# Attention sums kept in PSUM until their norm, the relation bias put down late, one more subtraction on TensorE, and new orders on every engine

**Profile.** One profiled execution on the slowest core, in us unless ns is written; L12 is line 12 of the kernel. 1 busy time (PEld: TensorE's weight loads), 2 busy tenths in 40 slices (PEclk: granted clock), 3 DMA queues, 4 the chain that ended last, 5 costly groups with the idle time before them and its releaser, 6 DMA issues.

```text
span 133.6 us, 3070 instructions; the slowest of 8 cores (130.7 to 133.6 us)
## 1 busy us (share of the span) xinstructions
PE 117.4 (88%) x1012; PEld 100.6 (75%) x1012; DVE 100.6 (75%) x392; ACT 91.3 (68%) x204; POOL 64.1 (48%) x126
## 2 busy tenths in 40 slices
PE   6939999986999498988999999999999999998650
PEld 6829987564685395766577799999999999997540
DVE  0279998877389999499999595645468874699992
ACT  3129999999669699997999862564642535761551
POOL 7700644699959996999994003010003300034261
PEclk9999999997799999999999999999999999999995
DMA  3999974111000000000000000000000000000013
GB/s 67 202 313 315 314 272 129 63 35 51 0 0 0 0 7 0 0 5 0 0 0 5 0 0 7 0 2 0 0 5 0 0 0 0 5 0 0 15 43 102
DMA packets 3759, 6.54 MB, mean 49 GB/s; under 512 B 416, under 2 KB 2592, under 8 KB 3616
## 3 DMA queue, kind: packets, MB, share of 16 engines
q1 hardware_dynamic: 3312, 5.96, 14.6%
q10 hardware_dynamic: 432, 0.39, 1.6%
HBM read 5.83 MB, written 0.52 MB: 48 GB/s over the span
## 4 chain that ended last, share of the span: by engine, by line
PE 60%; DVE 14%; ACT 14%; issue 6%; POOL 4%; POOLq 0%; DVEq 0%
ACT area L589 9%; DVE area L984 4%; PE bank_D L320 4%; PE bank_H L525 3%; PE bank_H L302 3%; ACT area L596 3%; POOL area L843 3%; DVE area L942 2%; DVE stat L925 2%; PE bank_D L415 2%; PE bank_F L415 2%; PE bank_F L424 2%; PE bank_F L416 2%; PE bank_D L416 2%; PE bank_D L424 2%
## 5 line engine op out<-in xcount | busy, mean ns | idle before, releaser
L855 POOL TENSOR_TENSOR stat<-stat,mhalf 128x2 f32<-128x2 f32 (+2 forms) x18 | 14.1, 786 | 37.2 <-DVE stat L932 30.7
L589 ACT ACTIVATE area<-area,he 128x256 f32<-128x256 f32 x64 | 26.9, 503 | 2.1 <-DVE small L984 2.0
L843 POOL TENSOR_SCALAR area<-area,small 128x256 f32<-128x256 f32 x40 | 19.9, 515 | 5.9 <-ACT area L589 3.5
L785 POOL TENSOR_TENSOR w_lo<-w_raw,w_hi 128x256 fp32r<-128x256 f32 x13 | 9.2, 745 | 0.1
L942 DVE TENSOR_SCALAR x<-area,stat 128x128 f32<-128x128 f32 x16 | 7.3, 498 | 0.6 <-POOL stat L855 0.6
L302 PE MATMUL bank_H<-cst,area 128*128 128x128 f32 x40 | 7.0, 281 | 0.8 <-ACT area L596 0.6
L302 PE MATMUL bank_B<-cst,area 128*128 128x128 f32 x28 | 5.0, 277 | 2.1 <-DVE small L984 1.9
L320 PE MATMUL bank_D<-area,he 128*32 128x256 f32 x64 | 4.9, 430 | 1.9 <-ACT area L596 1.9
L302 PEld LDWEIGHTS bank_H<-cst,area 128*128 128x128 f32 x40 | 4.8, 145 | 2.2 <-issue 1.9
L925 DVE BATCH_NORM_STATS2 stat<-area 128x6 f32<-128x128 f32 x24 | 5.9, 286 | 0.4
L596 ACT ACTIVATE area<-bank_H 128x512 f32<-128x512 f32 x10 | 6.0, 598 | 0.1
(11 more groups left out here) (418 smaller groups left out, 419.9 us busy)
## 6 DMA issues: line engine op xcount, KB each, us to landing
w_raw<-in_consts SPq DMA_DIRECT2D x1, 1664.0 KB, 13.4
adjT<-in_adjT SPq DMA_DIRECT2D x4, 256.0 KB, 3.0
adj<-in_adj SPq DMA_DIRECT2D x3, 256.0 KB, 6.8
cst<-in_consts SPq DMA_DIRECT2D x1, 697.0 KB, 8.9
x<-in_x SPq DMA_DIRECT2D x4, 128.0 KB, 9.0
out<-area SPq DMA_DIRECT2D x3, 128.0 KB, 1.7
xT<-in_xT ACTq DMA_DIRECT2D x2, 128.0 KB, 4.8
adj<-in_adj SPq DMA_DIRECT2D x2, 128.0 KB, 5.5
```

The lines of the kernel that those rows point to most:

```text
L589: last = act.activation(low[g][:, hp, t, h, :], sc[g][:, hp, t, h, :], ACT.Prelu, bias=he[g][:, t, at:at + 1], alpha=SLOPE)
L785: last = gp.tensor_tensor(w_lo[:, at:at + step], w_raw[:, at:at + step], w_hi[:, at:at + step].bitcast(F32), ALU.subtract)
L843: last = gp.tensor_scalar(low[g][:, hp, t, h, :], low[g][:, hp, t, h, :], 1.0, small[a][g][:, 2, at:at + 1], ALU.mult, ALU.add)
L855: last = gp.tensor_tensor(rstd, var, mhalf[:, 0:kinds * n].rearrange("p (k t) -> p k t", k=kinds), ALU.pow)
```

**Starting point.**

| what | before |
|---|---|
| time, median of 3 (lowest to highest) | 135.5 us (135.11 to 135.68) |
| the profiled execution's own time | 135.42 us |
| its span, slowest core (all cores) | 133.6 us (130.7 to 133.6) |
| busy: TensorE, VectorE, ScalarE, GpSimd | 117.4, 100.6, 91.3, 64.1 us |
| TensorE's granted clock over the span, cores of die 0 and die 1 (median) | 0.987 and 0.999 |

**Computes.**

```python
x = _layernorm(x + _L0(x, adj, ...))   # attention, 4 heads of 32: softmax over leaky(e_i + e_j), masked by adj
x = _layernorm(x + _L1(x, adj, ...))   # attention with an edge term, then leaky(x + agg + bias)
x = _layernorm(x + _L2(x, ...))        # 17-tap convolution, distance-weighted messages, a GRU cell
x = _layernorm(x + _L3(x, adj, ...))   # norm, adj @ (h W_rel) + b_rel + h W_root, relu
```

```python
# L0, the core of it (L1 has the same core)
e = e_i[:, :, :, None] + e_j[:, :, None, :]
e = jnp.where(e > 0, e, LRELU_SLOPE * e)
e = jnp.where(adj[:, None, :, :] > 0, e, NEG_INF)
attn = jax.nn.softmax(e, axis=-1)
out = jnp.einsum('bhnm,bhmd->bhnd', attn, h)
...
# L3
h = layer_norm(x, ln_gamma, ln_beta)
agg = jnp.einsum('bij,bjh->bih', adj, h)
conv = jnp.einsum('bkh,ho->bko', agg, W_rel) + b_rel + jnp.einsum('bkh,ho->bko', h, W_root)
return x + jax.nn.relu(conv)
```

**Modification.** One more entry of the table is "pe": graph 2 of the first attention layer has its maximum subtracted by 16 more accumulated transposes on TensorE, and its `shift` calls on GpSimd are gone. The division by the softmax sum, the residual sum and the input of the norm stay in the PSUM bank of the aggregate that was turned back, in place; the bank is given free by the norm instead of by the division. `bias_rel` moves from the first attention layer to the gates (graph 0) and to the place right before the last layer's products (graphs 1 to 3), so that the banks E, G, A and C serve other results until then. All four lists of calls are in a new order, with new bank names; the work on the second layer's last graph now stands behind the first convolutions, and the weights' split on ScalarE stands earlier.

```diff
-SUBTRACT = [["pe", "pe", "pool", "pool"],
+SUBTRACT = [["pe", "pe", "pe", "pool"],
             ["pe", "pool", "pool", "pool"]]
...
-        att, y01 = tiled(in_area(2 * N, N)), tiled(in_area(3 * N, N))
-        y1a, y1b = tiled(in_area(4 * N, N)), tiled(in_area(5 * N, N))
+        y1a = tiled(in_area(4 * N, N))
...
             def back01(a, g, name):
                 pe.wait_ge(sem(f"l{a}_agg"), g + 1)
-                dst = claim(name, f"o{a}", f"l{a}_att", g)
+                dst = claim(name, f"o{a}", f"l{a}_x", g)
...
-            aggregate(0, 1, name="H"); turn_scores(0, 3, 2, name="D"); bias_rel(0, name="E"); bias_rel(1, name="G")
-            bias_rel(2, name="A"); turn_scores(0, 1, 2, name="B"); bias_rel(3, name="C"); back01(0, 1, name="H")
...
-            turn_scores(1, 2, 0, name="D"); spread(1, 1, 2, name="B"); aggregate(1, 0, name="D"); turn_x1(3, name="B")
...
-            aggregate(1, 1, name="D"); spread(1, 1, 3, name="B"); turn_scores(1, 1, 2, name="H")
-            turn_scores(1, 0, 2, name="F"); back01(1, 1, name="D"); turn_x2(0, name="B"); aggregate(1, 2, name="F")
-            places(0, name="H"); back01(1, 2, name="F"); conv1(0, name="D"); turn_scores(1, 1, 3, name="B")
...
-            aggregate(1, 3, name="H"); conv1(1, name="B"); message(1, name="F"); gather(0, name="D")
-            back01(1, 3, name="F"); places(1, name="B"); fir_high('odd', 0, 5, 0, name="H")
...
-            gate_early(0, 1, name="D"); gate_low(2, 0); gate_high(0, 1); places(2, name="H")
...
-            gate_low(2, 1); fir_high('even', 5, 9, 1); fir_low('odd', 1); places(3, name="F"); fir_low('even', 1)
...
-            turn_h(1, name="B"); gate_early(1, 3, name="H"); back2(2, name="F"); gate_high(1, 3); convolve_root(0)
-            gate_low(1, 3); convolve_root(1); relate(0, name="D"); relate(1, name="H"); convolve3(0)
...
-            relate(2, name="B"); convolve3(2); turn_h(3, t=0, name="B"); turn_h(3, t=1, name="E")
-            relate(3, t=0, name="B"); convolve_root(3, t=0); convolve_root(3, t=1); relate(3, t=1, name="E")
...
+            aggregate(1, 0, name="A"); spread(1, 1, 2, name="B"); aggregate(0, 3, name="F"); back01(1, 0, name="B")
...
+            aggregate(1, 1, name="E"); turn_x2(0, name="B"); places(0, name="C"); message(0, name="G")
...
+            distances(0, name="D"); conv1(0, name="C"); aggregate(1, 2, name="E"); turn_x1(3, name="C")
...
+            spread(1, 0, 3, name="C"); conv1(1, name="B"); spread(1, 1, 3, name="D"); places(1, name="G")
+            message(1, name="H"); fir_high('odd', 0, 5, 0, name="B"); gate_early(1, 0, name="F")
...
+            aggregate(1, 3, name="D"); message(2, name="E"); places(2, name="A"); back01(1, 3, name="D")
...
+            bias_rel(0, name="C"); turn_x2(3, name="D"); gate_low(1, 0); gate_high(1, 1); gate_early(2, 1, name="A")
...
+            message(3, name="D"); state_new(3, name="H"); gate_low(2, 0); gate_low(2, 1); places(3, name="E")
...
+            back2(2, name="H"); gate_high(1, 3); gate_low(1, 3); turn_h(0, name="D"); turn_h(1, name="G")
+            bias_rel(1, name="A"); bias_rel(2, name="B"); bias_rel(3, name="E"); convolve_root(0); convolve_root(1)
+            back2(3, t=0, name="G"); relate(0, name="D"); back2(3, t=1, name="F"); relate(1, name="D"); convolve3(0)
+            turn_h(2, name="D"); convolve3(1); convolve_root(2); turn_h(3, t=0, name="D"); relate(2, name="H")
+            relate(3, t=0, name="D"); turn_h(3, t=1, name="C"); convolve3(2); relate(3, t=1, name="C")
...
-            exps(0, 2, 1); exps(0, 3, 1); leaky(0, 0, 2); exps(0, 2, 2); leaky(0, 0, 3); sums_out(0, 1); exps(0, 3, 2)
...
-            exps(0, 1, 2); leaky(0, 1, 3); exps(0, 0, 2); split_weights(); sums_out(0, 2); exps(0, 3, 3); copy_x1T(0)
...
+            copy_he(0, 3); leaky(0, 1, 1); exps(0, 0, 0); copy_weights(1); exps(0, 2, 0); exps(0, 3, 0); exps(0, 1, 0)
...
+            split_weights(); exps(0, 2, 1); exps(0, 3, 1); exps(0, 2, 2); exps(0, 3, 2); leaky(0, 0, 2); copy_x1T(0)
...
+            exps(1, 0, 3); copy_state(2); sums_out(1, 3); relu_message(2); distance_rows(2); first_conv(2)
...
-            margins(0); margins(1); margins(2); margins(3); set_up(); extend1(); shift(0, 1, 2); low_bias()
-            shift(0, 0, 2); root(0, 0); shift(0, 0, 3); shift(0, 1, 3); root(0, 1); add_bias1(0); split_weights(0, 4)
-            add_bias1(1); root(0, 2); split_weights(4, 7); split_weights(7, 10); add_bias1(2); split_weights(10, 13)
-            sum_weights(); root(0, 3); shift(1, 1, 1); shift(1, 0, 1); shift(1, 1, 2); shift(1, 0, 2); root(1, 0)
-            add_bias1(3); low_sums(); h1_zero(0); shift(1, 0, 3); shift(1, 1, 3); x2_bias(0); root(1, 1); h1_zero(1)
-            root(1, 2); h1_zero(2); x2_bias(1); h1_zero(3); root(1, 3); x2_bias(2); x2_bias(3); root(2, 0); root(2, 1)
+            margins(0); margins(1); margins(2); margins(3); extend1(); set_up(); low_bias(); root(0, 0)
+            split_weights(0, 4); add_bias1(0); split_weights(4, 7); shift(0, 1, 3); root(0, 1); split_weights(7, 10)
+            split_weights(10, 13); shift(0, 0, 3); root(0, 2); sum_weights(); add_bias1(1); add_bias1(2)
+            shift(1, 0, 1); shift(1, 1, 1); low_sums(); h1_zero(0); root(1, 0); shift(1, 1, 2); shift(1, 0, 2)
+            root(0, 3); x2_bias(0); h1_zero(1); root(1, 1); add_bias1(3); x2_bias(1); h1_zero(2); root(1, 2)
+            shift(1, 1, 3); x2_bias(2); shift(1, 0, 3); root(1, 3); h1_zero(3); x2_bias(3); root(2, 0); root(2, 1)
...
                 rden, o = small[a][g][:, 3, :], place[f"o{a}", g, None]
                 dve.wait_ge(sem(f"l{a}_o_full"), g + 1)
                 link(dve.reciprocal(rden, o[:, N:2 * N].rearrange("p (k d) -> p k d", d=DH)[:, :, 0]))
-                ins = dve.tensor_tensor(att[g].rearrange("p t (h d) -> p (t h) d", d=DH),
-                                        o[:, 0:N].rearrange("p (k d) -> p k d", d=DH),
-                                        rden.unsqueeze(2).broadcast_to([P, NT * HEADS, DH]), ALU.mult)
-                ins.then_inc(sem(f"l{a}_att"), 1)
-                dve.wait_ge(sem(f"l{a}_att"), g + 1)
+                by_head = o[:, 0:N].rearrange("p (k d) -> p k d", d=DH)
+                link(dve.tensor_tensor(by_head, by_head, rden.unsqueeze(2).broadcast_to([P, NT * HEADS, DH]), ALU.mult))
+                return tiles(o)
 
             def finish0(g):
 
-                divide(0, g)
+                y = divide(0, g)
                 dve.wait_ge(sem(f"x0_loaded_{g}"), 16)
-                link(dve.tensor_tensor(y01[g], att[g], x0[g][:], ALU.add))
-                moments(0, g, y01[g])
+                link(dve.tensor_tensor(y, y, x0[g][:], ALU.add))
+                moments(0, g, y)
 
             def finish1(g):
 
-                divide(1, g)
+                y = divide(1, g)
                 dve.wait_ge(sem("l1_xb"), g + 1)
-                link(dve.tensor_tensor(y1a[g], att[g], xb1[g][:], ALU.add))
-                link(dve.scalar_tensor_tensor(y1b[g], y1a[g], 0.5, y1a[g], ALU.mult, ALU.max))
-                link(dve.tensor_tensor(y01[g], y1b[g], x1[g][:], ALU.add))
-                moments(1, g, y01[g])
+                link(dve.tensor_tensor(y1a[g], y, xb1[g][:], ALU.add))
+                link(dve.scalar_tensor_tensor(y, y1a[g], 0.5, y1a[g], ALU.mult, ALU.max))
+                link(dve.tensor_tensor(y, y, x1[g][:], ALU.add))
+                moments(1, g, y)
 
             def norm0(g):
 
                 dve.wait_ge(sem("l0_rstd"), g + 1)
-                normalised(0, g, y01[g], x1[g]).then_inc(sem("l0_x"), 1)
+                normalised(0, g, tiles(place["o0", g, None]), x1[g]).then_inc(sem("l0_x"), 1)
 
             def norm1(g):
 
                 dve.wait_ge(sem("l1_rstd"), g + 1)
-                normalised(1, g, y01[g], x2[g]).then_inc(sem("l1_x"), 1)
+                normalised(1, g, tiles(place["o1", g, None]), x2[g]).then_inc(sem("l1_x"), 1)
 
...
-            extend0(1); edges0(0); extend0(0); maxima(0, 1, 0); maxima(0, 0, 0); edges0(1); floors(0, 0)
-            maxima(0, 0, 1); maxima(0, 1, 1); pads(0); pads(1); pads(2); edges1(0); floors(0, 1); edges0(2); edges0(3)
-            maxima(0, 1, 2); maxima(0, 0, 2); extend1(); floors(0, 2); edges1(1); edges1(2); maxima(0, 0, 3)
-            finish0(0); maxima(0, 1, 3); pads(3); floors(0, 3); edges1(3); finish0(1); norm0(0); norm0(1); finish0(2)
-            maxima(1, 0, 0); maxima(1, 1, 0); norm0(2); floors(1, 0); maxima(1, 1, 1); maxima(1, 0, 1); finish0(3)
-            maxima(1, 0, 2); floors(1, 1); maxima(1, 1, 2); norm0(3); floors(1, 2); finish1(0); maxima(1, 0, 3)
...
+            extend0(1); edges0(0); extend0(0); maxima(0, 1, 0); pads(0); maxima(0, 0, 0); edges0(1); floors(0, 0)
+            maxima(0, 1, 1); edges0(2); edges0(3); maxima(0, 0, 1); edges1(0); floors(0, 1); extend1()
+            maxima(0, 1, 2); maxima(0, 0, 2); maxima(0, 0, 3); floors(0, 2); pads(1); pads(2); edges1(1); finish0(0)
```

(123 more changed lines are left out.)

15 lines of the change are left out of this document (removed).

**Forecast.** It took TensorE to bound the third layer, and no engine alone but waits between four ordered lists the attention layers. -3.0 - 0.8 - 0.5 + 1.8 = -2.5 us, from 135.5 to 133.0 us, between 129.6 and 136.2.

**Outcome.** Slower: a run takes 0.52% more time than it did.

| what | before | after |
|---|---|---|
| time, median of 17 runs each, side by side | 135.13 us | 135.91 us |
| ratio after to before, 95% interval | | 1.0052 [1.0035, 1.0069] |
| span of the profiled execution, slowest core | 133.6 us | 134.1 us |
| busy: TensorE, VectorE, ScalarE, GpSimd | 117.4, 100.6, 91.3, 64.1 us | 117.9, 101.3, 90.2, 58.7 us |
| spans of all cores | 130.7 to 133.6 us | 132.3 to 134.1 us |

A forecast was written before the change was run, and what follows sets the result against it.

The forecast's parts named there:

- TensorE's 4.56 us of gaps: Attention layers, three 8 us stretches: four freed banks and early convolutions fill two thirds of TensorE's idle time, gaining 3.0 us.
- the tail: End of the kernel, a chain on VectorE: keeps its work, the late bias falls into its pauses; counted as zero.
- half of an aggregate's loss at the lower clock: One aggregate after a pause took 3.43 us instead of 1.86; fewer pauses return half of 1.57 us, 0.8 us.
- the norm from PSUM and GpSimd's missing shifts: GpSimd loses 8 shifts, 4.1 us, and VectorE's 498 ns norm may shorten; together 0.5 us gained on the path.
- The added transposes: TensorE: 16 more transposes at 0.44 us for four, none hidden, cost 1.8 us.
- a pause of 3 us before the second pair's convolutions: Last graph's second layer comes too late; with the transposes and half the gaps filled, 138.0 us; slower overall had chance 0.22.

**Why the prediction was wrong.**

The prediction said 133.0 us, 2.5 us faster than before; the measured ratio was 1.0052 [1.0035, 1.0069], 135.91 us against 135.13. The time lies inside the stated range of 129.6 to 136.2 us, but on the other side of the kernel before.

**The main cause.** In the new order two VectorE instructions with both inputs in SBUF fall beside runs of GpSimd passes without gaps, and are held up to the end of the run: `floors` of graph 0 in the second layer takes 2.31 us where its kind takes 0.16, and the leaky step of `finish1` of graph 0 takes 2.10 us where its kind takes 0.43. TensorE stands still behind the first for 1.94 us, and right after that pause its clock is granted at 0.82 over 8 us. With nothing changed but gaps between GpSimd's pieces, the changed kernel took 132.13 us, 0.9773 [0.9758, 0.9787] of the kernel before; the 1.94 us pause was gone, and of TensorE's waits behind the second hold-up one of 0.8 us was gone and one of 0.9 us fell to 0.5. That the gaps have no such worth by themselves shows in the kernel before, where they made 1.0023 [1.0003, 1.0043].

**The step that failed.** The prediction took TensorE's 4.56 us of gaps in three stretches of the attention layers for waits between lists that four more banks would loosen, and counted two thirds of them, 3.0 us, as filled. They grew instead. TensorE's idle time, from the traces of all eight cores (means):

| TensorE idle | before | changed | changed, with gaps on GpSimd |
|---|---|---|---|
| 8 to 72 us, attention layers | 6.8 us | 8.6 us | 6.4 us |
| 72 us to the end | 6.7 us | 5.8 us | 5.8 us |

The sum had no term for VectorE instructions that GpSimd's passes hold up. The rows to be read were those of instructions that overlap a GpSimd pass: before, `floors` already took 0.70 us in place of 0.16, and the norm's mean of 498 ns, which the prediction cites, is made of norms from 333 to 766 ns. The diff moved GpSimd's passes (the weights' split, the low parts of the summed weights) as well as VectorE's `floors` and `finish1`, and nothing in the sum asked what would then lie beside what.

The size of the term fails too. With the hold-ups gone, the attention layers idle only 0.4 us less than before, not 3.0. The 3.0 us that the changed kernel with gaps gains on the kernel before come in part from places that the sum put elsewhere or at nothing: the tail, counted as zero, idles 0.9 us less, and no core falls to the lower clock in the attention layers any more. That this total is near the forecast 2.5 us is chance.

**The clock.** The prediction counted 0.8 us back, half of an aggregate's loss at the lower clock. After, the clock fell again, 0.82 between 40 and 48 us, and six of eight cores had a mean clock of 0.976 to 0.982 and spans of 133.4 to 134.1 us, the other two 0.989 and 0.991 and 132.4 us or less; before, three of eight had such a spell between 8 and 72 us. So nothing came back. With gaps on both sets of passes no core had one. The size was near: with gaps in the weights' split alone, executions in which some cores had the spell took about 1.2 us longer than those in which none had. That fits the prediction's mechanism, that fewer pauses keep the clock up, but no run changed the clock alone.

**The place of the sums.** For the norm from PSUM and GpSimd's missing shifts together 0.5 us were counted. With gaps, putting the sums back in SBUF alone raised the time from 132.13 to 134.04 us, 1.9 us. The mean of a norm fell by little, 498 to 403 ns; the worth lay in the sums and norms that no longer wait for GpSimd, 0.4 us each for three sums in a row. TensorE's idle time between 8 and 72 us rose from 6.4 to 7.8 us with the sums in SBUF. In the kernel with gaps the term was mis-sized by a factor of more than three, in the direction of the gain; what the place of the sums is worth without the gaps wasn't measured.

**The added transposes.** 1.8 us were counted as unhidden. Put into the kernel before, with GpSimd's 8 shifts left out and nothing else changed, they cost 0.7 us, 1.0051 [1.0034, 1.0068]: TensorE's busy time rose by 1.6 us on the cores at full clock, near the 1.8, and its idle time fell by 0.8 us, some of it in a wait for ScalarE that shrank from 1.9 to 1.4 us.

**The way to the other side.** The prediction's strongest way to a slower kernel was a pause of 3 us before the second pair's convolutions. It didn't come: TensorE is busy for 8.00 us of every 8 us from 72 to 120 us. The kernel was slower through hold-ups that no list shows, since no semaphore stands for them.

**How long an instruction is held.** The traces show whom a GpSimd pass holds up: instructions with two inputs in SBUF, and norms that read SBUF, and not those with one input in PSUM. The Trainium skill, "SBUF — State Buffer", section "SBUF: two separate sides", says that VectorE and GpSimd share a pair of ports as an exclusive lock, wanted by a VectorE instruction in a two-port mode, or with two SBUF inputs against a GpSimd instruction that reads SBUF, and kept for the whole instruction by whichever started first. On who waits, this trace agrees (2.31 us against 0.16 us). On how long, it goes further: the floors waited not for the one pass in progress, some 0.7 us long, but for the end of the run. In the kernel before, `floors` got in after one pass, with the run going on, on seven of eight cores (0.70 to 0.71 us). What decides between the two is left open; gaps between the passes were enough to let it in.

**What to carry to other kernels.**

When an order of work is changed, look in the old trace for VectorE instructions with two inputs in SBUF that overlap GpSimd passes, and ask which of them the new order puts beside a run: a 0.16 us step on the way to TensorE became 2.31 us. A run of GpSimd passes that nobody hurries for can be cut by a wait between its pieces; here that took the changed kernel from 135.9 to 132.1 us, though it did nothing for the old order. Intermediate sums kept in PSUM were worth more here than the difference of their own durations (1.9 us with the gaps in), since their readers didn't wait for GpSimd.

**What was not expected of the hardware.**

A VectorE instruction on 128x8 elements was held for 2.31 us by a run of GpSimd `TENSOR_TENSOR` passes of about 0.7 us each. With gaps the run's six passes took 4.77 us against 4.16 us without, so 0.6 us of GpSimd's time bought 2.0 us of VectorE's. Beside GpSimd's shifts, which read one large tile of SBUF and a column, the leaky step of the kernel before was hardly held: 0.58 us at most where it takes 0.43 alone.
